# Attention: value matmuls in blocks of three steps instead of two, the sums one step later

### What does this kernel compute?

```
def attention(h, Wqkv, bqkv, Wproj, bproj):
    B, L, _ = h.shape                                   # 2, 2048
    qkv = (h @ Wqkv + bqkv).reshape(B, L, 3, H, HD)     # H = 16, HD = 32
    q, k, v = jnp.moveaxis(qkv, 2, 0)
    attn = jnp.einsum('blhd,bmhd->bhlm', q, k) * HD ** (-0.5)
    attn = jax.nn.softmax(attn, axis=-1)
    out = jnp.einsum('bhlm,bmhd->blhd', attn, v).reshape(B, L, D)
    return out @ Wproj + bproj
```

### Which lines change?

Value blocks stood behind the third tile of every even step and took two steps each; they now stand behind that of steps 0, 2, 5, 8, 11 and 14 of a half and take 2, 2, 3, 3, 3 and 3 steps. The sums of the half before stand behind step 5, where they stood behind step 4; ScalarE's copy of them uses the same constant.

```diff
-        FINISH = 4
+        FINISH = 5
+
+        BLOCKS = {0: 2, 2: 2, 5: 3, 8: 3, 11: 3, 14: 3}
...
                     for c in range(4):
                         scores(g, step, c)
-                        if c == 2 and step % 2 == 0 and (g or step):
-                            behind(*divmod(g * ST + step - 2, ST))
-                            behind(*divmod(g * ST + step - 1, ST))
+                        if c == 2 and at in BLOCKS and (g or step):
+                            for back in range(BLOCKS[at], 0, -1):
+                                behind(*divmod(g * ST + step - back, ST))
                             if step % MT == FINISH and (g or step >= MT):
                                 finish(2 * g + step // MT - 1)
```

### Where does the old version spend its time?

How to read it: one execution, slowest core, us unless ns; L and a number is a source line. 1 busy time by engine, 2 the same in 40 slices (tenths; PEclk the granted TensorE clock), 3 DMA queues, 4 the chain that set the end, 5 groups by cost and what they waited for, 6 DMA issues and landing times. The chain is left out here.

```text
span 3308.2 us, 44377 instructions
## 1 busy us (share of the span) xinstructions
PE 3173.0 (96%) x16788; PEld 2165.2 (65%) x16788; DVE 1947.7 (59%) x3352; ACT 1568.8 (47%) x2879; POOL 1620.3 (49%) x800
## 2 busy tenths in 40 slices
PE   7899989998999999999999999999979799999998
PEld 5788877776555555555555555555438688888887
DVE  2477764465878778787787787787436322222221
ACT  0122224432666666666666666666645432222221
POOL 2366530000778778788788787787863000000000
PEclk9999989998999999999999999999989899999999
DMA  5143324635568767778667687667467421111100
GB/s 196 56 133 99 120 71 169 199 148 163 146 158 189 172 152 166 171 162 196 161 150 175 165 179 177 152 159 178 116 180 267 165 74 42 42 42 41 41 20 13
DMA packets 198866, 446.93 MB, mean 135 GB/s; under 512 B 65871, under 2 KB 87631, under 8 KB 167942
## 3 DMA queue, kind: packets, MB, share of 16 engines
q1 hardware_dynamic: 140006, 250.23, 22.3%
q0 software_dynamic: 18432, 134.23, 20.5%
q10 hardware_dynamic: 40224, 59.78, 7.7%
HBM read 157.39 MB, written 84.44 MB: 73 GB/s over the span
## 5 line engine op out<-in xcount | busy, mean ns | idle before, releaser
L1345 DVE TENSOR_REDUCE heads_mx<-att_pM 128x1 f32<-128x512 f32 x1984 | 1214.3, 679 | 325.2 <-PE att_pM L1400 324.2
L1330 ACT ACTIVATE att_prob<-att_pS 128x512 f32<-128x512 f32 x2048 | 1047.5, 618 | 360.9 <-PE att_pS L1447 354.4
L1263 POOL TENSOR_TENSOR att_acc<-att_acc,att_prob 128x2048 f32<-128x2048 f32 x224 | 1034.8, 4620 | 204.1 <-ACT att_prob L1330 193.6
L1415 PE MATMUL att_pO<-att_prob,att_V 128*32 128x512 f32 x4096 | 492.7, 598 | 0.0
L1447 PE MATMUL att_pS<-heads_q,heads_k 98*128 98x512 f32 x1024 | 424.2, 414 | 7.1 <-DMA heads_q<-att_nm 7.1
L1447 PE MATMUL att_pS<-att_qs,att_ks 98*128 98x512 f32 x1024 | 423.9, 418 | 2.4 <-ACT att_prob L1330 2.1
L1400 PE MATMUL att_pM<-att_ks,att_qs 96*128 96x512 f32 x1024 | 408.4, 399 | 0.0
L1400 PE MATMUL att_pM<-heads_k,heads_q 96*128 96x512 f32 x960 | 388.3, 409 | 3.4 <-PEq L107 3.4
L1985 PE MATMUL mlp_pu<-mlp_hs,mlp_W 128*128 128x512 f32 x1536 | 371.8, 391 | 12.4 <-POOL mlp_hs L1928 12.4
L1985 PEld LDWEIGHTS mlp_pu<-mlp_hs,mlp_W 128*128 128x128 f32 x1536 | 290.3, 189 | 73.4 <-POOL mlp_hs L1928 12.8
L1915 ACT ACTIVATE mlp_tu<-mlp_pu,keep_cols 128x512 f32<-128x512 f32 x128 | 88.3, 690 | 505.3 <-PE mlp_pu L1985 505.3
(11 more groups left out here) (237 smaller groups left out, 3723.3 us busy)
## 6 DMA issues: line engine op xcount, KB each, us to landing
att_gathered<-att_prob POOLq DMA_DIRECT2D x128, 1024.0 KB, 8.2
att_gathered<-att_prob SPq DMA_DIRECT2D x64, 1024.0 KB, 6.2
qk_d<-graph_LW SPq DMA_DIRECT2D x64, 512.0 KB, 2.8
heads_q<-qk_d ACTq DMA_DIRECT2D x21, 512.0 KB
heads_k<-qk_d ACTq DMA_DIRECT2D x21, 512.0 KB
att_qs<-qk_d ACTq DMA_DIRECT2D x21, 512.0 KB, 7.1
att_ks<-qk_d ACTq DMA_DIRECT2D x21, 512.0 KB, 10.5
gat_xT<-in_xT SPq DMA_DIRECT2D x32, 256.0 KB, 3.3
```

The lines of the kernel that those rows point to most:

```text
L1263: nc.gpsimd.tensor_tensor(acc[half][:], old[:], new[:], ALU.add).then_inc(added, 1)
L1330: nc.scalar.activation(prob[step % PR][:, c, :], pS[at % 3][:], ACT.Exp, scale=SCALE).then_inc(exp_done, 1)
L1345: nc.vector.tensor_reduce(mx[:, q // 4, q % 4:q % 4 + 1], bank(at)[:], AX.X, ALU.max).then_inc(m_read, 1)
L1415: last = nc.tensor.matmul(pO[c * HD:(c + 1) * HD, :], V[g % 2][:, mt, (c // 2) * HD:(c // 2 + 1) * HD], prob[step % PR][:, c, :], start=mt ...
```

### What were the times without the change?

| what | before |
|---|---|
| median of three runs | 3310.24 us (3308.21 to 3312.79) |
| the profiled execution: its time, its span | 3309.95 us, 3308.2 us |
| mean granted TensorE clock | 0.981 |
| busy share: PE, DVE, ACT, POOL | 96%, 59%, 47%, 49% |
| 900 to 2400 us (within the attention): PE, DVE, ACT, POOL busy | 1498.75, 1159.96, 1007.22, 1205.92 us |
| score matmuls, value matmuls, maxima in all | 2048, 4096, 1984 |

### What did the forecast say?

TensorE was taken to bound the attention, almost never idle between 900 and 2400 us. 3310 - 20 (transitions) + 46 (late banks) = 3336, a little less for a hidden part: 3334 us, 8 times in 10 between 3302 and 3352.

### Did it help?

Slower: a run takes 1.2% more time than it did.

| what | before | after |
|---|---|---|
| median | 3311.51 us (4 runs) | 3348.32 us (4 runs, 3346.42 to 3350.4) |
| ratio | 1 | 1.0116 (95%: 1.0102 to 1.0131) |
| span of the profiled execution | 3308.2 us | 3346.0 us |
| one half of the attention, mean of the first 29 | 50.36 us | 51.55 us |
| the last two halves together | 94.12 us | 102.08 us |

The changed kernel is slower by 37 us. The halves are measured between ScalarE's copies of the value bank, one a half (872.89 and 2333.45 before, 871.42 and 2366.25 after, 29 halves apart). The regular halves give 29 x 1.182 = 34.3 us and the last two 8.0; the first half and what follows the attention are some 4.5 us shorter in these two executions.

A forecast was written before the change was run, and what follows sets the result against it.

The forecast's parts named there:

- Two transitions fewer a half: Attention, TensorE going into a value block and out again: two blocks fewer in each of 32 halves, 64 x 0.32 = 20 us less.
- VectorE's late bank: Runs of 12 pairs: twelfth weight load 0.46 us late, some 0.1 hidden; TensorE loses 0.37 us each, 46 us in all.
- The turning falls into a long run: Turning of the maxima, now in a run of 12 pairs: should not get cheaper; no time of its own in the sum.
- The last half has no maxima and loses nothing: Last half of the attention: it has no maxima, so the long-run loss was counted for 31 halves only.
- The later sums cost nothing: Sums of the half before: first copies about one step later, their buffers needed four steps later; nothing expected from it.

### Why was the prediction right in its direction and short in its size?

The prediction was slower, 3334 us between 3302 and 3352; measured were 3348.3 us, after 3311.5 before. Of these 37 us the 29 regular halves gave 34.3, 1.18 us each, where the forecast had 4 x 0.37 - 2 x 0.32 = 0.84 us. The main cause of the measured outcome is the one it named: in a run of 12 score and maximum pairs TensorE needs a bank of the maxima every 0.469 us, VectorE gives one back every 0.60, and four banks carry that for ten pairs; the eleventh and the twelfth start late. Three such runs a half lose 0.32 us each, and the fourth, in which the maxima are also turned (their top is transposed through one of the four banks), loses 1.29. With the maximum taken over half the columns (423 instead of 681 ns each) the blocks of three steps took 3288.0 us and those of two 3300.3, 12 us less; with the whole maximum they were 37 us slower.

- *Two transitions fewer a half (from score matmuls to value matmuls and back) save 0.32 us each, 20 us in all.* Held for the transition itself. With VectorE relieved, the gap across a block of 24 value matmuls was 3.37 us against 2.51 for 16, and eight matmuls at 0.107 are 0.86: the transition cost the same and was paid less often. Of the 20 us, 12 showed as time in that pair of kernels, because the longer runs then met ScalarE's 0.50 us a score and the last two halves grew by 4 us. The Trainium skill, "TensorEngine Tiling (Array Packing)", Key Properties, says that "Changing tiling mode (not just tile) drains the TensorE"; the trace agrees in that the way from whole-array matmuls to 32-column ones and back costs 0.32 us, though no row shows the drain itself.
- *VectorE's late bank costs each long run 0.37 us: the twelfth weight load is 0.46 us late, and 0.1 of that is hidden.* The mechanism was right; the three runs without the turning lost 0.32 each. The load was 0.44 us late. The slack of 0.23 us between a load and its matmul hid all that it could, not 0.1, but the value block then started 0.12 us later behind the last maximum, so two smaller errors nearly cancelled.
- *The turning falls into a long run and should not get cheaper.* This is the term that was mis-sized: it was put at nothing, and the run with the turning lost 1.29 us where the turning had cost 0.31 before. That is 0.98 us a half instead of 0.37, some 0.6 x 29 = 18 us. The turned bank is one of the four, so in that run the last maximum had to wait for the ninth to be read and not for the eighth (0.60 us), and the reduction to the top, earlier in the run, pushed VectorE back by 0.37 us. Before, the reduction stood in a run of eight and cost nothing (3.27 us, as the others). With the transpose and the reads moved by one step, the turned bank was out of the way but its two reads came early in the next long run: one run was 0.60 us shorter, the next 0.50 longer, and the kernel took 3347.3 us.
- *The last half has no maxima and loses nothing.* Missed. The last half took 50.58 us instead of 45.73, and the one before it, in which the maxima end after ten of 16 steps, 51.50 instead of 48.39. With the maxima gone TensorE is paced by ScalarE, 0.50 us a score, and twelve such scores in a row instead of eight went along with a lower granted clock.

The last half, before and after (columns: stretch, its length, busy us and instructions of each engine, granted clock, DMA share, GB/s):

```profile
2381.84:2427.57 45.73, 44.03 (x225) 15.17 (x229) 0.25 (x1) 31.72 (x64) 36.99 (x14) 1.00 0.69 169
```

```profile
2417.75:2468.33 50.58, 49.32 (x225) 16.41 (x229) 0.25 (x1) 31.53 (x64) 38.45 (x14) 0.90 0.63 153
```

Inside it, after: twelve scores paced by ScalarE and the block behind them; then the two later blocks of three steps.

```profile
2435.00:2440.70 5.70, 5.64 (x12) 2.17 (x11) 0.00 (x0) 5.70 (x12) 0.53 (x1) 0.87 0.82 329
2440.70:2444.90 4.20, 4.20 (x27) 1.31 (x27) 0.00 (x0) 0.77 (x3) 4.20 (x2) 0.78 1.07 233
...
2450.10:2454.70 4.60, 4.60 (x27) 1.37 (x27) 0.00 (x0) 0.76 (x3) 4.60 (x3) 0.70 1.05 241
...
2459.60:2464.60 5.00, 5.00 (x27) 1.40 (x27) 0.00 (x0) 1.10 (x4) 4.86 (x2) 0.66 1.03 214
```

```profile
2440.73 3.67 PE L1417 MATMUL att_pO<-att_prob,att_V 128*32 128x512 f32 x24
...
2459.70 4.42 PE L1417 MATMUL att_pO<-att_prob,att_V 128*32 128x512 f32 x24
```

Three blocks of 24 took 3.67, 4.07 and 4.42 us where 2.78 is the rule at the full clock: 3.8 of the 4.9 us that the half lost. A mean of 0.78, 0.70 or 0.66 means that part of the stretch ran at 1.2 GHz and the rest at 2.4. The Trainium skill, "TensorE: Matmul & The Clock Gate", section "A second HAM failure mode: psum-queue depth-cycling", tells of a bf16 kernel that cycles through PSUM banks, and in which short idle times between groups of matmuls make the clock go back and forth between its two levels; the trace agrees in that the scores wait for their banks here and the clock moves between 0.66 and 1.00. In the last half before, with eight scores between blocks, the scores waited too and it stayed at 1.00.

The last half bears the blocks out in every kernel that was run: 45.7 and 45.8 us at a clock of 1.00 in the two with blocks of two steps only, 49.2 to 53.4 us at 0.84 to 0.93 in the five with blocks of three. The half before it does not: it took 48.4 us at 1.00 before, but 51.7 us at 0.93 with the same blocks and the shorter maximum, and 48.6 us at 1.00 with long runs in the second part of the half alone. So of the 8 us, 4.9 go with the long blocks, and for the other 3.1 the cause stays open. No run undid the fall of the clock alone, so that it is the cause inside the last half is read from the traces.

- *The later sums cost nothing.* Held. With the sums back at their old step, and long runs in the second part of the half alone, the kernel took 3335.6 us. With the sums late and VectorE relieved it took 3288.0. GpSimd's additions went from 4621 to between 4884 and 4896 ns wherever the sums were late, without a cost that any run showed.

### What carries over to other kernels?

An engine that is idle 20% of the time can still be the limit inside a burst. Before a burst is made longer, put the producer's and the consumer's intervals beside each other and count how many pairs the banks carry: here a run of eight fitted and a run of twelve did not, which a timeline shows and a busy share does not. What else the consumer does in that burst must be in the count, if it comes before the read that the last pair waits for (0.37 us for one small reduction), and so must every bank that another result takes in it (one more read to wait for, 0.60 us). And look at the phases where one of the paired streams is missing, since there another engine sets the pace.

### What did the runs show of the hardware that was not expected?

VectorE's maximum of a 128x512 fp32 bank took 681 ns and, in a queue of them, 0.60 us from start to start; over 128x256 it took 423 ns. The 256 columns less are 258 ns less. The Trainium skill, "VectorE: DVE Perf Modes", gives VectorE's clock as 0.96 GHz (Specifications) and lists `tensor_reduce` as 1x only ("The perf-mode tier table (the rule you actually need)"). At one column a cycle 256 columns would be 267 ns, an estimate from that page; the trace agrees within some 3%.

TensorE's granted clock fell in a stretch in which its busy time reads 5.64 of 5.70 us. There it had twelve matmuls to do, 0.50 us apart, where in the other stretches a matmul of this size starts every 0.469 / 2 = 0.23 us; the busy time counts modelled ends and doesn't show such gaps. The kernel before, with each maximum taken over half the columns, showed 0.93 in its last half but one (51.66 us where the whole maxima had 48.39), so in that half the lower clock is seen with blocks of two steps as well.
